# A GRU scan and a top-2 expert layer on one core: expert pages worked between the recurrent matmuls

### What is the reference?

```python
def cell(h, x):
    gi = x @ W_ih + b_ih
    gh = h @ W_hh + b_hh
    r = sigmoid(i_r + h_r); z = sigmoid(i_z + h_z)
    n = tanh(i_n + r * h_n)
    h_new = (1.0 - z) * n + z * h
...
router_logits = x / norm @ router_w
rw, selected_experts = top_k(softmax(router_logits), 2)
rw = rw / sum(rw)
for e in range(8):
    out = out + combine[:, e, None] * (x @ Wa[e] @ Wb[e])
return x_in + out
```

### What was edited?

The expert layer moves into `recurrence`, and `routed_ffn` goes. Only the two chosen experts of a token are multiplied.

Every 32 steps (128 tokens, a window) the states, now kept in an SBUF ring of 64 steps with the router's columns between its halves (`ring_rw`), are multiplied by themselves and the router on PE (`logits`), turned to rows by one DVE transpose (`turn_window`), stored to and loaded from DRAM (`store_h`, `load_nat`), and ranked by DVE (`rank`). Two small matmuls (PE `places`) count the tokens ahead in each expert's list. POOL works out rows, and with four indirect DMAs scatters the `h` rows and (token, weight) records into per-expert lists in DRAM; `count_pages` keeps track of full pages of 128 tokens.

From block 6 on, five pages a block (ten in the last) are processed in the recurrence: 55. A page is loaded two steps ahead, turned by DVE (`turn_rows`), multiplied by its `Wa` in two halves in two steps (`hidden`), copied by ACT, multiplied by `Wb` in two halves in two more (`output`), scaled by ACT and added to `out` by an indirect DMA with add; SP copied `x` to `out` before. The last window is routed after the last step; then 17 more pages run (9 that may be full, 8 partly filled) in a tail, in which POOL waits for each scatter before the next.

`tile_schedule` now puts one tile between P0 and P1 and two after P1. `gi` chunks are 4 steps, `W_ih` tiles have two slots. The start state is prepared after the split of `W_hh` and after all of the first `gi` is stored.

```diff
-    counts = [(0, 2)] + [(3, 1) if t in extra else (2, 1) for t in range(1, steps - 2)] + [(0, 0)] * 2
+    counts = [(0, 2)] + [(2, 2) if t in extra else (1, 2) for t in range(1, steps - 2)] + [(0, 0)] * 2
...
+AT_LOGITS = {1: 0, 33: 1}
+AT_ROWS = {2: 0, 34: 1}
+AT_RANK = {3: 0, 35: 1}
+AT_PLACE = {4: 0, 36: 1}
+        return {"load": at(-2), "turn": at(0), "load_b": at(1), "u0": at(1), "u1": at(2), "take_u": at(2),
+            "y0": at(4), "y1": at(5), "finish": at(6),
+            "finished": at(8)}
+STEADY = turns([7, 17, 27, 40, 50])
+FINAL = turns([6, 11, 16, 21, 26, 31, 39, 44, 49, 54])
...
+            dve.wait_ge(w_low, PIECES)
+            dve.wait_ge(start_in, DMA * NQ * 2)
+            for s in range(2):
+                dve.wait_ge(gi_out[s], DMA * NM // 2)
+            nc.vector.transpose(rows_t.rearrange("p (q c) i -> p q c i", q=2),
+                                rows.rearrange("p q (c i) -> p q c i", i=Q)).then_inc(start_t, 1)
...
+            def turn_window(v, half):
+                dve.wait_ge(nat_free, v + START)
+                nc.vector.transpose(hn.rearrange("p b (c i) -> p b c i", i=Q),
+                                    window_at[half].rearrange("p t c b -> p b c t")).then_inc(hn_ready, 1)
+            def turn_rows(k):
+                dve.wait_ge(raw_in, (k + 1) * (DMA * NQ))
+                dve.wait_ge(u_done, k + START)
+                nc.vector.transpose(ht.rearrange("p c (g i) -> p g c i", i=Q),
+                                    raw.rearrange("p g (c i) -> p g c i", i=Q)).then_inc(ht_ready, 1)
...
+            def logits(v, half):
+                for c in range(NC):
+                    for b in range(B):
+                        ins = nc.tensor.matmul(ps_r[b * Q:(b + 1) * Q, 0:Q + E], window_at[half][:, :, c, b],
+                                               against[half][:, :, c, b], start=(c == 0), stop=(c == NC - 1))
+                ins.then_inc(lg_done, 1)
+            def hidden(k, part):
+                if part == 0:
+                    pe.wait_ge(ht_ready, k + (START + 1))
+                    pe.wait_ge(wa_in, (k + 1) * DMA)
+                    pe.wait_ge(y_ready, k * 2 + START)
+                for c in range(part * NC // 2, (part + 1) * NC // 2):
+                    for j in range(NQ):
+                        ins = nc.tensor.matmul(ps_y[j * Q:(j + 1) * Q, 0:P],
+                                               wa_x[:, c * P + j * Q:c * P + (j + 1) * Q], ht[:, c, :],
+                                               start=(c == 0), stop=(c == NC - 1))
+            def output(k, hf):
+                if hf == 0:
+                    pe.wait_ge(us_ready, k + (START + 1))
+                    pe.wait_ge(wb_in, (k + 1) * DMA)
+                pe.wait_ge(y_ready, k * 2 + (START + hf))
+                for j in range(NQ):
+                    ins = nc.tensor.matmul(ps_y[j * Q:(j + 1) * Q, 0:HALF], us[:, j * Q:(j + 1) * Q],
+                                           wb_x[:, hf * HALF:(hf + 1) * HALF], start=True, stop=True)
+                ins.then_inc(y_done, 1)
...
+                    products(t, 1, 0).then_inc(mm_done[0], 1)
+                    products(t, 1, 1).then_inc(mm_done[1], 1)
+                    project(tiles[1], n + 1, WL)
+                    if t in AT_LOGITS:
+                        logits(n * 2 + AT_LOGITS[t], AT_LOGITS[t])
+                    if t in AT_PLACE:
+                        places(n * 2 + AT_PLACE[t])
+                    if t in plan["u0"]:
+                        hidden(k + plan["u0"][t], 0)
...
+            for q in range(NT):
+                pool.wait_ge(z_y_ready, 2 * (q + 1))
+                nc.gpsimd.indirect_dma_start(
+                    out=out_rows, out_offset=bass.IndirectOffsetOnAxis(ap=z_list[q % SETS][:, 0:1].bitcast(U32), axis=0),
+                    in_=z_row[q % 2], in_offset=None, bounds_check=B * T - 1, oob_is_err=False,
+                    compute_op=ALU.add).then_inc(y_out, DMA)
+                pool.wait_ge(y_out, DMA * (DONE + q + 1))
+                pool.sem_inc(z_free, 1)
```

More of the change, by code:

```diff
@@ L6 @@
 BF16 = mybir.dt.bfloat16
+I32 = mybir.dt.int32
+U32 = mybir.dt.uint32
 ALU = mybir.AluOpType
@@ new lines, in recurrence @@
+        diff, slot = small[:, 7:9], small[:, 9:11]
+        list_n = [small[:, 11 + i * REC:11 + (i + 1) * REC] for i in range(PER)]
+        gram = sb("gram", [P, Q])
+        top = sb("top", [P, E])
+        top_i = sb("top_i", [P, E], U32)
+        one = sb("one_hot", [P, 2, E])
+        sel = sb("selected", [P, 2, E])
+        taken = sb("taken", [P, E], BF16)
+        next_row = sb("next_row", [P, 2, E])
+        pos = sb("pos", [P, 2 * E])
+        slot_i = sb("list_row", [P, 2], U32)
+        rec = sb("record", [P, 2, REC])
@@ L208, in block_loads @@
                     if t % CH == CH - 1 and t // CH + 2 < NCH:
+                        for k in range(2):
+                            sp.wait_ge(h_ready[k], n * TB + (t + 2))
                         load_gi(n, t // CH + 2)
-                    if t == TB - 2:
+                    if not last and t == TB - 2:
                         for s in range(2):
@@ L241, in _ @@
+            sp.wait_ge(x_copied, DMA * NB)
+            for s in range(WL):
+                sp.wait_ge(w_i_in[s], DMA * NQ * (NM // WR + (NB - 1) * (NM // WL) + 1))
         @block.gpsimd
@@ new lines, in _ @@
+            v = 2 * NB
+            weigh(v)
+            set_slots(v)
+            for i in range(4):
+                list_rows(v, i)
+            count_pages(v)
+            ts(tail_row[:, 0:ND], where[0:1, DONE:FULL], 1.0, 0.0, ALU.mult, ALU.add)
+            ts(tail_f[:, :], where[0:1, DONE:FULL], 1.0 / STRIDE, -0.47, ALU.mult, ALU.add)
+            ts(tail_e[:, :], tail_f[:, :], float(E - 1), None, ALU.min, ALU.bypass)
+            pool.sem_inc(tail_ready, 1)
+            tt(rest[:, :], next_row[:, 0, :], page[:, :], ALU.subtract)
@@ new lines, in _, with late_hidden @@
+            for lo, hi, experts in PHASES:
+                with pe.Fori(lo, hi) as trip:
+                    for s in range(TRIP):
+                        steps(trip * TRIP + s, experts, False)
+            steps(NB - 1, True, True)
+            for k in range(2):
+                pe.wait_ge(parts_ready[k], T + 1)
+            logits(2 * NB, 0)
+            places(2 * NB)
+            pe.wait_ge(gi_read, NB * NM)
+            def late_hidden(q):
+                pe.wait_ge(z_ht_ready, q + 1)
+                pe.wait_ge(z_wa_in[q % SETS], DMA * (q // SETS + 1))
+                if q >= 2:
+                    pe.wait_ge(z_us_ready, q - 1)
+                for c in range(NC):
+                    for j in range(NQ):
+                        ins = nc.tensor.matmul(ps_i[q % 2][j * Q:(j + 1) * Q, 0:P],
+                                               z_wa[q % SETS][:, c * P + j * Q:c * P + (j + 1) * Q], z_ht[q % 2][:, c, :],
+                                               start=(c == 0), stop=(c == NC - 1))
+                ins.then_inc(z_u_done, 1)
```

1072 lines of the change are left out of this document (643 added, 429 removed).

### What does the profiler show before the change?

How to read it: one execution, slowest core, us unless ns; L and a number is a source line. 1 busy time by engine, 2 the same in 40 slices (tenths; PEclk the granted TensorE clock), 3 DMA queues, 4 the chain that set the end, 5 groups by cost and what they waited for, 6 DMA issues and landing times. The chain is left out here.

```text
span 10443.8 us, 514933 instructions
## 1 busy us (share of the span) xinstructions
PE 10306.6 (99%) x224320; PEld 5931.5 (57%) x224320; DVE 5474.2 (52%) x29233; ACT 1273.0 (12%) x4694; POOL 44.4 (0%) x63
## 2 busy tenths in 40 slices
PE   7999999999999999999999999999999999999999
PEld 4555555555555555555555555555555555554444
DVE  4555555555555555555555555555555555553111
ACT  2111111111111111111111111111111111111110
POOL 0000000000000000000000000000000000000000
PEclk9999999999999999999999999999999999999999
DMA  6111111111111111111111111111111111002111
GB/s 144 38 40 40 36 44 37 41 37 40 39 41 39 37 42 37 40 37 40 39 41 39 37 41 37 41 39 39 40 39 40 37 40 37 19 11 83 48 51 45
DMA packets 997367, 442.56 MB, mean 42 GB/s; under 512 B 507680, under 2 KB 978720, under 8 KB 994080
## 3 DMA queue, kind: packets, MB, share of 16 engines
q1 hardware_dynamic: 992352, 397.12, 14.9%
q0 software_dynamic: 2752, 12.61, 0.4%
HBM read 325.66 MB, written 83.89 MB: 39 GB/s over the span
## 5 line engine op out<-in xcount | busy, mean ns | idle before, releaser
L449 PE MATMUL gh_ps<-w_hh_parts,h_parts 128*12 128x288 bf16 (+1 forms) x196608 | 8346.4, 326 | 65.3 <-DVE h_parts L368 48.6
L449 PEld LDWEIGHTS gh_ps<-w_hh_parts,h_parts 128*12 128x12 bf16 x196608 | 4767.9, 88 | 3348.6 <-DVE h_parts L368 386.1
L317 DVE STREAM_TRANSPOSE gh<-gh_ps 128x288 f32<-128x288 f32 (+1 forms) x2048 | 1193.7, 583 | 2492.3 <-PE gh_ps L449 2489.8
L468 PE MATMUL gi_ps<-x_t,w_ih_tile 128*32 128x256 f32 x24576 | 1656.9, 381 | 47.0 <-DMA w_ih_tile<-in_L_cond_W_ih 47.0
L417 ACT ACTIVATE gate<-pre 128x24 f32<-128x24 f32 (+1 forms) x2048 | 472.8, 231 | 7165.1 <-DVE pre L330 7165.1
L468 PEld LDWEIGHTS gi_ps<-x_t,w_ih_tile 128*32 128x32 f32 x24576 | 739.6, 110 | 636.5 <-DMA w_ih_tile<-in_L_cond_W_ih 52.3
L323 DVE TENSOR_REDUCE gh_sum<-gh 128x36 f32<-128x108 f32 (+1 forms) x2048 | 652.4, 319 | 71.1
L338 DVE TENSOR_TENSOR r_cand<-h_cand,gate 128x12 f32<-128x12 f32 (+1 forms) x2048 | 359.5, 176 | 603.7 <-ACT gate L417 603.7
L350 DVE TENSOR_TENSOR zn<-one_minus_z,cand 128x12 f32<-128x12 f32 (+1 forms) x2048 | 359.2, 175 | 423.6 <-ACT cand L420 407.5
L420 ACT ACTIVATE cand<-cand_in 128x12 f32<-128x12 f32 (+1 forms) x2048 | 445.1, 217 | 1103.8 <-DVE cand_in L341 1103.8
L772 PE MATMUL ps_u<-ht,wa 128*128 128x512 f32 x1024 | 449.4, 593 | 0.0
(11 more groups left out here) (75 smaller groups left out, 1187.1 us busy)
## 6 DMA issues: line engine op xcount, KB each, us to landing
w_ih_tile<-in_L_cond_W_ih SPq DMA_DIRECT2D x1548, 128.0 KB, 2.8
gi_scratch<-gi_stage SPq DMA_DIRECT2D x384, 128.0 KB, 1.9
gi<-gi_scratch SPq DMA_DIRECT2D x128, 384.0 KB, 4.6
x_raw<-in_x SPq DMA_DIRECT2D x272, 64.0 KB, 2.1
h_scratch<-h SPq DMA_DIRECT2D x512, 32.0 KB, 1.5
h_raw<-h_scratch SPq DMA_DIRECT2D x8, 2048.0 KB, 7.5
x_nat<-in_x SPq DMA_DIRECT2D x8, 2048.0 KB, 11.9
out<-y_out SPq DMA_DIRECT2D x64, 256.0 KB, 2.0
```

The costliest lines, as they stand in the source:

```text
L317: nc.vector.transpose(gh[k][:, :, :, :], ps[k][sp_][:, 0:GATES * n * Q].rearrange("p (q c i) -> p q c i", q=GATES, i=Q))\
L449: ins = nc.tensor.matmul(ps[k_out][t % 2][j * Q:j * Q + SPLIT * B, 0:GATES * (o1 - o0) * Q], h_parts[:, (t - 1) % 2, c, :, :].rearrange("p ...
L468: ins = nc.tensor.matmul(ps_i[m % 2][j * Q:(j + 1) * Q, 0:COLS], w_i[m % WR][:, c, j * Q:(j + 1) * Q], x_t[:, c, :, :].rearrange("p t b -> ...
```

### What were the times without the change?

| | us |
|---|---|
| median of 3 runs | 10442.82 (10440.33 to 10443.16) |
| profiled execution, its own time | 10445.52 |
| span of its trace | 10443.8 |

### What was predicted before the run?

PE's own work was taken to bound the kernel. Start 141.8 + 1, first 960 steps 9099.4, last block 569.8 and tail 215 gave a span of 10027.0, time 10026 us, range 9905 to 10310.

### Did it help?

The edit saved 5.2% of the run time.

The changed kernel takes 9898.4 us (median of 4 runs, 9894.5 to 9903.4) against 10442.5 for the kernel before, measured beside it: ratio 0.948, 95% interval 0.9468 to 0.9492, some 12 us either way. The forecast was 10026 with a range of 9905 to 10310: the sign was right, and so was what bounds the kernel, but the time fell 128 us under the forecast and 7 under the range, because most of the prices of PE's small pieces and the zero for the tile order were wrong. The profiled execution took 9896.98 with a span of 9895.2, and the rest of the text compares that span with the forecast's 10027.0: 131.8 us to be explained.

The account below looks back on a forecast made before the run.

Parts of the forecast that it names:

- The tile order: Steps with one tile, P1, two tiles: same PE work, 9.09 us, gain taken as 0, at most 39.6.
- What bounds the kernel: Recurrence and expert layer: PE's own work, busy 8761.3 of 8800.9 us and 919.8 of 923.0.
- Pages on PE: Pages in blocks 6 to 14: hidden 2.3, output 1.7, changes 0.1; 4.1 us each, 184.5 for 45.
- Logits: Router matmuls per window: 3.4 us a set, bounds 2.3 and 6, thirty times, 102 us.
- The start: Start state made after the store of gi: first step's work later, +1 us.
- The last block: Last 64 steps: 11 us for ten pages and 5 for two logits, 553.8 to 569.8 us.
- DVE's additions and the waits: Recurrence: new DVE work falls into its idle 2.51 us a step, new waits are met in time; 0 each.
- Rival A: Recurrence: POOL's work holds DVE up, +160 us, 10186; chance 0.14.
- Rival C: Hidden and logits: 32-column weight loads not hidden under short matmuls, +210 us, 10236; chance 0.10.
- Rival D: Recurrence: some wait stops it once a page, 7.6 us each, no gain, about 10440; chance 0.02.
- The tail: After the last step: 45 us of list making and blanking, 17 pages at 10 us, 215 together.
- Rival B: Tail scatters: over 34 us a page makes it slower than before, 10536 at 40; chance 0.09.

Follow-up runs that it names:

- the two kernels before: The kernel before as it was, 10442.5 us, and the kernel before with the new order of projection tiles alone, 10415.8 us, ratio 0.9978.
- The dense piece: Changed kernel with both operands of the logits' 32 pieces read side by side in the ring instead of every 32nd word: 9857.1 us, ratio 0.9441.

### Why the prediction missed, step by step

| us | forecast | measured | difference |
|---|---|---|---|
| start and first step (to its end) | 165.5 | 159.7 | -5.8 |
| logits, 30 sets | 3.4 each | 1.91 | -44.7 |
| pages between steps, 45 | 4.1 each | 3.46 | -28.8 |
| places, 30 | 0.4 each | 0.05 | -10.5 |
| tile order | 0 | -23.6 | -23.6 |
| last block | 569.8 | 562.6 | -7.2 |
| tail | 215 | 203.0 | -12.0 |
| rest | | | +0.8 |
| span | 10027.0 | 9895.2 | -131.8 |

The tile order's -23.6 is the difference of steps 1 to 959 between the two kernels before (8787.1 and 8763.5 us).

**What bounds the kernel** was right: PE's own work, and an added matmul costs its full length. **The removal** was right.

The steps that failed are the price of PE's small pieces, 84 of the 132 us (logits, pages and places), and the zero for the tile order, 24.

**Pages on PE** failed in one term. hidden was put at 2.3 by the earlier trace rows, a row taken while the clock was still half at the switch's low level; the same group 116 us later gives 1.66, and measured are 1.74 for hidden and 1.72 for output, the 3.46. The earlier trace rows had shown the clock of that stretch, 0.53, and the prediction used that figure for the tail, not for its own row.

**Logits** failed in the same row and in the rule behind it. "If the weight loads set the pace" was the wrong condition: columns do, and 40 columns a record are a third of that row's 128. The dense piece is 0.60, below the lower bound of 2.3, and so is the strided one with 1.91; the range's lower end, which took 2.3, lies 13 us too high by that alone. The stride was under-rated: half as much again in the forecast, 3.2 times in the run. ACT's ratio of 1.9 was no upper bound for PE. The two errors partly cancelled, by luck. The Trainium skill, Advanced Engine Details and Errata, section Memory Cachelines, which the prediction weighed and rated too low, has the direction right. **Places**, eight records of 8 columns, was put at 0.4 without a row and took 0.05 us.

**The tile order** failed by its reading: the argument named the very slack that was gained, 5.30 to 5.73, but set the chain's 8.64 against P1's 9.09 alone. Part 0 of the chain is there 5.16 after P1's start, 0.14 ahead of P0, and one undisturbed step could not show the hesitations of DVE that break it. The prediction wrote that up to 39.6 us might be won and left them out of the range. With a fifth of them in it, the range would have held the time.

**The start** took P0 at 2.93 and did not ask for its clock after an idle PE: the change cost 3 us, not 1, and the -5.8 of the table is luck. **The last block** has the prices of hidden and logits again: at 0.87 for a half of hidden and 1.91 for logits its steps exceed 8.52 by less, and it grew by 8.8 us, not 16.

**DVE's additions and the waits** cost nothing, as said: plain steps stand at 9.09 to 9.10 with POOL and SP at their new work. Rival A's price is 6 us for far more POOL work than the kernel has. Rival C is the opposite of what happened, since the loads add next to nothing to the columns. Rival D shows nowhere: PE has no idle time ahead of hidden or output.

**The tail** was right in size, in part by luck. A page was put at 10 and took 8.8 here and 10.1 when nine were added; the list making took 36 in place of 45, and neither a wait of 14 for the first page nor the 12 after the last scatter was in the sum. Rival B's 34 us a page was far off.

### What carries over to other kernels?

Before a duration is taken from a row, look at the granted clock of its stretch and at the other rows of the same group; the first of eight was the one that did not fit. Price a short matmul by the moving columns of its records and a strided operand by a run, since 1.3 us of stride on a 0.6 us piece was the largest gain found in the changed kernel, 40 us, and took one line to remove. Where an order of work gives a chain more slack, count the steps that miss it over the whole stretch, not in one step.

### What did the runs show of the hardware?

- Reading 32 or 40 float32 columns at a 128-byte step made PE's pieces 3.2 times as long (1.91 us against 0.60), shared between the stationary and the moving side.
- DVE's 12 and 20 values at a step of 288 bytes cost 5 and 9% (176 ns against 167, 188 against 173), while its transpose of 1024 values gained 40% from a dense source (1236 ns against 2062).
- Adding in an indirect scatter raised POOL's issue of 128 rows from 963 to 1552 ns, and a page of the tail by 1.6 us.
- At four column groups of 32 the moving columns set PE's pace, 0.21 to 0.23 ns a column of a record, with 64 weight loads beside them.
- DVE hesitates between two of its own operations, 0.39 us in the step shown, at distances that are mostly whole multiples of 128 of its records; part 0's chain is 3.10 us in the median and 3.30 at the 90th percentile.
